# The attention over picked keys, three steps later within a tile

## The chip, the cores and the metric

The kernel runs on one core of one Trainium2 chip. The metric is the device time of one execution in microseconds (us); the time before is the median of three runs. One more execution was recorded by the hardware profiler, and every row below comes from that one.

## The reference

A batch of 4 sequences of 512 rows with 256 features, all in fp32, goes through two layers: attention (4 heads), experts (64, four per row, and shared ones), a second attention, and a linear layer. The change is in the second attention, once for each tile of 128 rows:

```python
h = jnp.einsum('bsd,fd->bsf', xn, W1)
pair = jax.nn.relu(h[:, :, None, :] - h[:, None, :, :] + b1)          # 128 features of each pair of rows
pair = jax.nn.relu(jnp.einsum('bijf,gf->bijg', pair, W2) + b2)        # 64 features
sim = jnp.einsum('bijg,og->bijo', pair, W3)[..., 0] + b3[0]           # one similarity per pair
sim = sim.at[:, diag, diag].set(0.0)
_, top_idx = jax.lax.top_k(sim, k_sparse)                             # the best 51 of 512 keys
scores = scores + mask[:, None, :, :]                                 # all other keys are masked
attn = jax.nn.softmax(scores, axis=-1)                                # 32 heads of 2 dimensions
ao = jnp.einsum('bhij,bhjd->bhid', attn, v)
```

## The kernel before, in words

The part around the change is `pairwise_attention`. There are 16 tiles of 128 rows, and each tile has 16 steps; a step does 8 rows against the 512 keys of their sequence, so the loop has 256 steps. Four engines work at it together:

- The first layer of a pair is one instruction per row of a step: VectorE does five or six of the eight (`first_layer`, L1286), ScalarE the others (`first_layer_on_scalar`, L1564). They write `unit1`, which has four buffers, so VectorE's step t waits until TensorE's products of step t - 4 are complete (the wait at L1284).
- TensorE does `second_layer` (L1717) into `spre` in two halves of a step, and `third_layer` (L1727), which adds the similarities of the step up in `ssims`. The profile has 32 matmul records of L1717 and 8 of L1727 per step. ScalarE turns `spre` into `unit2` between them (`second_unit`, L1570), half by half, and once per tile it takes the sums off (`take_sim`, L1576).
- A tile's search needs its complete sums, so it is done one tile later (`found = n - 1`) on VectorE. It has seven rounds: each finds the eight best keys (`find_best`, L1296 and L1298) and, ahead of the next round, strikes them out (`drop_best`, L1302). `ROUND_AT` says at which step of the tile each round stands. Round 0 also clears the diagonal (L1292).
- Each round releases eight indirect DMAs on GpSimd (L1174; three in the last round, 51 in all), each of which gathers one key and value row for each of the 128 rows of the tile into `got`, two tiles' buffers in turn. The first gather of a search waits for VectorE's use of that buffer two tiles back (`USED`).
- Two tiles later (`keys_of = n - 2`) VectorE does the attention over the keys picked, in pieces that stand between the rows of the first layer: `ask`, `weigh_near_keys` (L1325), `add_near_dims` (L1331), `weigh_far_keys` (L1336), `add_far_dims` (L1344), `find_peak` (L1349), `take_peak_off` (L1353). ScalarE then does the exps of the near keys (`weights_of_keys`, L1580) and of the last ones (`weights_of_last_keys`, L1585; it waits until `weigh_values` is through, as both use one PSUM region). VectorE goes on with `add_up_near` (L1358), `weigh_values` (L1366), `add_up_last` (L1362), `weigh_last_values` (L1371), `mix_values` (L1381) and `normalise` (L1385), of which the last four stand in the tile after (`values_of = n - 3`).

The order is written out by hand. `between(ve, n, u, late)` is called twice in VectorE's step u of tile n: with `late` false behind the first three rows of the first layer, and with `late` true behind the fourth. Behind the 16 tiles VectorE finishes tile 13, searches tile 15 in one go, and then closes: attention of the tiles 14 and 15 and the last linear layer, group by group.

Of the kernel before, what the change touches and what calls it, by code (L numbers as in the profile page):

```python
# [20 lines left out]
TILES = N // P  # L21
# [989 lines left out]
def pairwise_attention(k):  # L1011
# [30 lines left out]
    with ExitStack() as local:  # L1042
# [409 lines left out]
                                    op1=ALU.mult).then_inc(closing, n.up())  # L1452
            assert n.now() == closing_before(g + 1)

        ROUND_AT = (5, 6, 9, 10, 11, 14, 15)

        def between(ve, n, u, late):

            values_of, keys_of, found = n - 3, n - 2, n - 1
            if 0 <= values_of < TILES:  # L1460
                if u == 0 and not late:
                    weigh_values(ve, values_of, 1)
                elif u == 3 and not late:
                    add_up_last(ve, values_of)
                    weigh_last_values(ve, values_of)
                elif u == 3:
                    mix_values(ve, values_of)
                elif u == 4 and not late:
                    normalise(ve, values_of)
            if 0 <= found < TILES:  # L1470
                if u == ROUND_AT[0] and late:
                    clear_diagonal(ve, found)
                if u in ROUND_AT:
                    r = ROUND_AT.index(u)
                    if not late and r:
                        drop_best(ve, found, r - 1)
                    elif late:
                        find_best(ve, found, r)
            if 0 <= keys_of < TILES:
                if u == 4 and not late:  # L1480
                    ask(ve, keys_of)
                    weigh_near_keys(ve, keys_of, 0)
                elif u == 4:
                    weigh_near_keys(ve, keys_of, 1)
                elif u == 5 and not late:
                    add_near_dims(ve, keys_of)
                elif u == 7 and late:
                    weigh_far_keys(ve, keys_of)
                    add_far_dims(ve, keys_of)
                elif u == 8 and not late:  # L1490
                    find_peak(ve, keys_of)
                elif u == 8:
                    take_peak_off(ve, keys_of)
                elif u == 13 and not late:
                    add_up_near(ve, keys_of)
                elif u == 13:
                    weigh_values(ve, keys_of, 0)

        @block.vector
        def _(ve):  # L1500
# [10 lines left out]
            for n in range(TILES):  # L1511
                for u in range(STEPS):
# [15 lines left out]
                    ahead(ve, n * STEPS + u)  # L1528
                    for j in second[1:]:
                        first_layer(ve, n * STEPS + u, j)  # L1530
            weigh_values(ve, TILES - 3, 1)
            finish_keys(ve, TILES - 3)
            ve.wait_ge(products, 2 * END)
            ve.memset(late_flat[KW:KW + 1, 0:1024], 1.0).then_inc(placed, 1)
            clear_diagonal(ve, TILES - 1)
# [121 lines left out]
        def _(act):  # L1657
# [10 lines left out]
            for t in range(END):  # L1668
                n, u = divmod(t, STEPS)
                for h in range(2):  # L1670
                    second_unit(act, t, h)
                    for j in ON_SCALAR[(t + LEAD) % len(ON_SCALAR)][h]:
                        first_layer_on_scalar(act, t + LEAD, j)
                for b in range(1, B):
                    if t == SPREAD_AT[b]:
                        take_roots(act, b)
                    if t == TURN_AT[b]:
                        take_xt(act, b)
                    if t == QKV_AT[b]:
                        take_h(act, b)  # L1680
                if u == 0 and n:
                    take_sim(act, n - 1)
                if u == 8 and n >= 2:
                    weights_of_keys(act, n - 2)
                if u == 14 and n >= 2:
                    weights_of_last_keys(act, n - 2)
            take_sim(act, TILES - 1)
            keep_ao(act, 0)
# [240 lines left out]
```

## Time and profile before

| | |
|---|---|
| median of 3 runs | 2554.56 us (2540.4 to 2564.9) |
| the profiled execution | 2547.89 us, span 2546.2 us |
| granted TensorE clock, mean | 0.889 of full speed |
| TensorE matmul busy | 1957.1 us, 77% |
| VectorE busy | 1405.2 us, 55% |
| ScalarE busy | 1235.4 us, 49% |
| GpSimd busy | 1033.5 us, 41% |

The span is the time from the first to the last instruction of the profiled execution; the time of the execution is 1.7 us longer. Busy shares are means over the stages, of which the loop over 256 steps (some 547 to 2396 us) is the longest. "Idle before" is the time an engine stood still ahead of an instruction, with what ended it; "issue" means that nothing the profile shows was waited for, and "remote" that the profile found no releaser.

### The profile page before, as it was taken

Reading aid. Unit: us, or ns where it says so; the run is one execution under the profiler, and the core shown is the slowest. Engines: PE = TensorE matmul, PEld = TensorE weight load, DVE = VectorE, ACT = ScalarE, POOL = GpSimd, SP = SyncE. Lnnn points to the kernel's source line nnn. Section 1 sums busy time; section 2 is a strip of 40 time slices with the busy share of each in tenths; the row PEclk is TensorE's granted clock in tenths of the full one; section 3 lists DMA queues with packets and bytes.
Section 4 is the critical chain, followed back from the end, with each engine's and each line's share of the span. In section 5 each row is a group of like instructions: output and inputs, shape, how many; then the busy total and the mean of one; then the engine's idle time right before and its main releaser. Section 6 shows DMA issues by size and latency. Waiting matters only on the chain.

```text
span 2546.2 us, 35266 instructions
## 1 busy us (share of the span) xinstructions
PE 1957.1 (77%) x13179; PEld 742.9 (29%) x13179; DVE 1405.2 (55%) x3070; ACT 1235.4 (49%) x1749; POOL 1033.5 (41%) x1077
## 2 busy tenths in 40 slices
PE   7986399958878778796878787787978688786735
PEld 4444266612223222131222122221223122221213
DVE  5674133457546456474746465664746465654625
ACT  4551013337556547373646466563745456563412
POOL 0004617573344352525353534525253534526350
PEclk9998699969999889798989899997989899998956
DMA  8003459831111010101010101101010111101110
GB/s 303 33 8 111 137 158 368 305 89 49 30 37 30 24 38 16 42 17 38 25 35 23 37 26 29 35 19 42 19 38 27 35 27 29 35 20 42 27 46 25
DMA packets 101321, 157.37 MB, mean 62 GB/s; under 512 B 23968, under 2 KB 70304, under 8 KB 101152
## 3 DMA queue, kind: packets, MB, share of 16 engines
q0 software_dynamic: 39488, 92.87, 12.4%
q1 hardware_dynamic: 44256, 45.47, 5.5%
q10 hardware_dynamic: 17408, 16.78, 1.9%
q8 instruction: 106, 1.74, 0.3%
q14 instruction: 63, 0.52, 0.1%
HBM read 109.94 MB, written 45.09 MB: 61 GB/s over the span
## 4 chain that ended last, share of the span: by engine, by line
PE 49%; another core or an unknown queue 21%; DVE 9%; issue 8%; ACT 6%; POOL 1%; DMA 0%; ACTq 0%; DVEq 0%; POOLq 0%
PE spre L1717 31%; PE ssims L1727 6%; ACT sunit L1570 4%; DVE sunit L1286 3%; PE ebank L915 3%; PE ebank L855 2%; ACT sunit L1564 2%; PE ebank L929 2%; PE ebank L902 1%; PE ebank L866 1%; DVE w1raw L1381 1%; DVE wqkraw L1298 1%; PE spre L1813 1%; DVE wqkraw L1296 1%
## 5 line engine op out<-in xcount | busy, mean ns | idle before, releaser
L1717 PE MATMUL spre<-sunit,w2t 128*32 128x512 f32 x8192 | 1179.0, 637 | 338.7 <-issue 140.5
L1174 POOL DMA_INDIRECT sgot<-kv_rows,wqkraw x816 | 802.5, 983 | 1039.9 <-DVE wqkraw L1298 772.6
L1286 DVE TENSOR_SCALAR sunit<-hneg,hplus 128x512 f32<-128x512 f32 x1344 | 584.0, 487 | 738.5 <-remote 473.8
L1570 ACT ACTIVATE sunit<-spre,b 128x1024 f32<-128x1024 f32 x512 | 570.6, 1115 | 822.0 <-remote 615.9
L1717 PEld LDWEIGHTS spre<-sunit,w2t 128*32 128x32 f32 x8192 | 346.6, 115 | 1110.3 <-issue 835.5
L1564 ACT ACTIVATE sunit<-hneg,hplus 128x512 f32<-128x512 f32 x704 | 483.0, 714 | 0.0
L1727 PE MATMUL ssims<-sunit,bands 128*32 128x512 f32 x2048 | 395.1, 615 | 45.1 <-issue 40.5
L1727 PEld LDWEIGHTS ssims<-sunit,bands 128*32 128x32 f32 x2048 | 94.8, 113 | 282.2 <-issue 269.5
L1152 POOL DMA_INDIRECT sgot<-slot_out,slot x64 | 71.6, 1118 | 57.4 <-DVE x L1184 21.0
L833 ACT ACTIVATE epxt<-ebank 128x512 f32<-128x512 f32 x64 | 38.2, 598 | 99.2 <-DVE eyout L810 46.3
L641 POOL DMA_INDIRECT slot_rows<-rows,slot x64 | 64.0, 1000 | 45.5 <-DVE slot L709 26.3
L866 PE MATMUL ebank<-eswd,ehid 128*128 128x256 f32 x128 | 33.9, 414 | 56.4 <-issue 56.4
L650 POOL DMA_DIRECT2D exin<-slot_rows x64 | 46.7, 731 | 74.5 <-PE ebank L902 72.5
L616 POOL MEMSET ebefore<- 128x128 f32 x1 | 0.2, 205 | 185.9 <-POOLq L220 185.9
L826 ACT ACTIVATE esg<-ebank 128x512 f32<-128x512 f32 x16 | 9.6, 598 | 128.5 <-PE ebank L855 90.5
L915 PE MATMUL ebank<-epxt,ewgu 128*64 128x128 f32 x1024 | 70.0, 279 | 2.1 <-issue 1.6
L803 DVE TENSOR_TENSOR ephid<-ebank,epsg 128x128 f32<-128x128 f32 x64 | 18.7, 292 | 85.3 <-ACT epsg L840 62.8
L353 DVE TENSOR_REDUCE a0negpeak<-a0scores 128x1 f32<-128x512 f32 x64 | 43.9, 687 | 39.6 <-PE a0scores L483 39.6
L915 PEld LDWEIGHTS ebank<-epxt,ewgu 128*64 128x64 f32 x1024 | 54.9, 136 | 13.4 <-issue 13.4
L1381 DVE TENSOR_REDUCE w1raw<-sprod 128x64 f32<-128x3328 f32 x16 | 57.7, 3609 | 0.1
L406 ACT ACTIVATE a0wt<-a0turn 128x512 f32<-128x512 f32 x64 | 38.3, 601 | 39.5 <-PE a0turn L491 39.5
L791 DVE TENSOR_TENSOR ehid<-ebank,esg 128x512 f32<-128x512 f32 x16 | 11.0, 691 | 80.6 <-remote 47.7
(274 smaller groups left out, 1720.6 us busy)
## 6 DMA issues: line engine op xcount, KB each, us to landing
slot_rows<-blank SPq DMA_DIRECT2D x4, 4096.0 KB, 27.3
ewgu<-gate_up SPq DMA_DIRECT2D x128, 128.0 KB
exin<-slot_rows POOLq DMA_DIRECT2D x64, 256.0 KB
slot_out<-eyout ACTq DMA_DIRECT2D x64, 256.0 KB
sgot<-kv_rows,wqkraw POOLq DMA_INDIRECT x816
ewd<-L_ffn_wd SPq DMA_DIRECT2D x40, 64.0 KB
x<-L_attn_x SPq DMA_DIRECT2D x4, 512.0 KB, 4.6
out<-sunit SPq DMA_DIRECT2D x3, 512.0 KB, 2.9
```

The source lines that it names most:

```text
L641: pool.indirect_dma_start(out=xs[:, :], out_offset=bass.IndirectOffsetOnAxis(ap=slot[:, t, j:j + 1], axis=0), in_=rows[:, t, :], in_offset ...
L855: mm = pe.matmul(bank[:, dst, :], w[:, h, c, :], xt[:, c, b * S:(b + 1) * S], start=c == 0, stop=c == C - 1)
L866: mm = pe.matmul(bank[:, SHARED_OUT + j // 2, (j % 2) * D:(j % 2) * D + D], hid[:, u % 2, j * P:(j + 1) * P], swd[:, h, :], start=h == 0 a ...
L915: mm = pe.matmul(bank[e * FE:(e + 1) * FE, GATE_BANKS[m % 2], z * P:(z + 1) * P], wgu[:, r, e, z, c, :], pxt[:, m % 2, e, c, :], start=c = ...
L1152: pool.indirect_dma_start(out=back[:, t % BACK, j, :], out_offset=None, in_=k.slot_out[:, :], in_offset=bass.IndirectOffsetOnAxis(ap=k.slo ...
L1174: pool.indirect_dma_start(out=got[:, n % 2, key, :], out_offset=None, in_=k.kv_rows[n // TB][:, :], in_offset=bass.IndirectOffsetOnAxis(ap ...
L1286: ve.tensor_scalar(out, a, c, 0.0, ALU.add, ALU.max).then_inc(on_vector, 1)
L1381: ve.tensor_reduce(mixed, by_head(prod[:, :, :, :]), AX.XY, ALU.add).then_inc(attend, 1)
L1564: act.activation(out, a, ACT.Relu, bias=c).then_inc(on_scalar, 1)
L1570: act.activation(unit2[:, t % 2, 2 * h:2 * h + 2, :], pre[:, h, :, :], ACT.Relu, bias=b2[:, 0:1]).then_inc(hidden, 1)
L1717: mm = pe.matmul(pre[32 * g:32 * g + 32, h, c % 2, :], k.w2t[:, 32 * (g % 2):32 * (g % 2) + 32], unit1[:, t % R, 2 * c + g // 2, :], start ...
L1727: mm = pe.matmul(simp[32 * c:32 * c + 32, :], bands[:, 32 * u:32 * u + 32], unit2[:, t % 2, c, :], start=u == 0, stop=u == STEPS - 1, skip ...
```

## The change

VectorE's pieces of the attention over picked keys are called at other steps. Query and near keys go from step 4 to 7, the near sum over dimensions from 5 to 8, the far keys from 7 to 8, the peak and its subtraction from 8 to 10. The sum of the near weights goes from step 13 to step 0 of the next tile, the two halves of the near values from steps 13 and 0 to step 1, the last weights and values stay at step 3 but stand later in it, the mix goes from 3 to 4 and the norm from 4 to 5. Rounds 3 and 4 of the search go from steps 10 and 11 to 11 and 12. On ScalarE the near exp goes from step 8 to 11 and the last one from 14 to 15. Behind the loop the rest of tile 13 is longer accordingly.

```diff
-        ROUND_AT = (5, 6, 9, 10, 11, 14, 15)
+        ROUND_AT = (5, 6, 9, 11, 12, 14, 15)
...
                 if u == 0 and not late:
-                    weigh_values(ve, values_of, 1)
-                elif u == 3 and not late:
+                    add_up_near(ve, values_of)
+                elif u == 1:
+                    weigh_values(ve, values_of, int(late))
+                elif u == 3 and late:
                     add_up_last(ve, values_of)
                     weigh_last_values(ve, values_of)
-                elif u == 3:
+                elif u == 4 and not late:
                     mix_values(ve, values_of)
-                elif u == 4 and not late:
+                elif u == 5 and not late:
                     normalise(ve, values_of)
...
-                if u == 4 and not late:
+                if u == 7 and not late:
                     ask(ve, keys_of)
                     weigh_near_keys(ve, keys_of, 0)
-                elif u == 4:
+                elif u == 7:
                     weigh_near_keys(ve, keys_of, 1)
-                elif u == 5 and not late:
+                elif u == 8 and not late:
                     add_near_dims(ve, keys_of)
-                elif u == 7 and late:
+                elif u == 8:
                     weigh_far_keys(ve, keys_of)
                     add_far_dims(ve, keys_of)
-                elif u == 8 and not late:
+                elif u == 10 and not late:
                     find_peak(ve, keys_of)
-                elif u == 8:
+                elif u == 10:
                     take_peak_off(ve, keys_of)
-                elif u == 13 and not late:
-                    add_up_near(ve, keys_of)
-                elif u == 13:
-                    weigh_values(ve, keys_of, 0)
...
-            weigh_values(ve, TILES - 3, 1)
-            finish_keys(ve, TILES - 3)
+            mix_keys(ve, TILES - 3)
...
-                if u == 8 and n >= 2:
+                if u == 11 and n >= 2:
                     weights_of_keys(act, n - 2)
-                if u == 14 and n >= 2:
+                if u == 15 and n >= 2:
                     weights_of_last_keys(act, n - 2)
```

## Rows read from the trace of the kernel before

**Rows 1.** The costliest groups: busy us, mean ns of one, idle before.

```profile
L1717 PE MATMUL spre<-sunit,w2t 128*32 128x512 f32 x8192 | 1179.0, 637 | 338.7 <-issue 140.5
L1174 POOL DMA_INDIRECT sgot<-kv_rows,wqkraw x816 | 802.5, 983 | 1039.9 <-DVE wqkraw L1298 772.6
```

**Rows 2.** Line L1576, odd tiles: duration ns, first and last start.

```profile
L1576 ACT ACTIVATE wfraw<-ssims,b x8: 677/693/705, 774.6 to 2396.0; 128x512 f32<-128x512 f32 x8
```

**Rows 3.** TensorE in order of time, two undisturbed steps: start us, us.

```profile
1000.00 3.64 PE L1717 MATMUL spre<-sunit,w2t 128*32 128x512 f32 x32
...
1004.30 3.64 PE L1717 MATMUL spre<-sunit,w2t 128*32 128x512 f32 x32
```

**Rows 4.** Stretches: us, then PE, PEld, DVE, ACT, POOL busy (instructions), PEclk, DMA, GB/s.

```profile
1000.00:1017.20 17.20, 17.20 (x165) 6.33 (x161) 16.96 (x29) 16.57 (x22) 0.00 (x0) 1.00 0.00 1
...
1017.50:1042.30 24.80, 17.86 (x100) 4.50 (x96) 16.02 (x33) 8.61 (x12) 15.96 (x16) 0.82 0.16 43
1044.30:1078.50 34.20, 22.55 (x94) 4.61 (x86) 9.06 (x23) 6.73 (x9) 22.91 (x24) 0.70 0.17 47
1092.80:1111.10 18.30, 12.85 (x96) 4.89 (x92) 10.31 (x23) 8.33 (x11) 10.95 (x11) 0.93 0.15 40
1139.60:1174.90 35.30, 22.67 (x128) 5.27 (x120) 17.94 (x37) 10.73 (x14) 24.03 (x24) 0.88 0.16 45
1177.80:1202.50 24.70, 16.48 (x99) 3.70 (x95) 8.44 (x21) 8.77 (x11) 15.82 (x16) 0.91 0.16 43
1212.30:1230.70 18.40, 14.74 (x108) 3.63 (x100) 10.37 (x23) 8.75 (x12) 11.06 (x11) 1.00 0.15 40
...
693.50:707.50 14.00, 10.89 (x87) 3.31 (x90) 9.11 (x29) 5.68 (x7) 7.73 (x8) 0.94 0.21 58
707.50:732.00 24.50, 14.92 (x95) 3.94 (x91) 8.44 (x22) 7.58 (x10) 15.60 (x16) 0.92 0.16 44
```

**Rows 5.** What ended GpSimd's idle time ahead of L1174: us, times.

```profile
  DVE wqkraw L1298: 772.6, 46
```

**Rows 6.** GpSimd in order of time, three gathers: start us, us, idle before.

```profile
1044.30 0.95 POOL L1174 DMA_INDIRECT sgot<-kv_rows,wqkraw  x1 [6.27 <-DVE wqkraw L1298]
...
1054.46 0.94 POOL L1174 DMA_INDIRECT sgot<-kv_rows,wqkraw  x1 [0.30 <-issue]
...
1092.79 1.03 POOL L1174 DMA_INDIRECT sgot<-kv_rows,wqkraw  x1 [18.56 <-DVE wqkraw L1298]
```

**Rows 7.** VectorE in order of time, steps 9 to 11 of one tile.

```profile
1043.34 0.69 DVE L1298 FIND_INDEX8 wqkraw<-wqkraw,wfraw 128x8 uint32<-128x512 f32 x1
...
1045.25 1.28 DVE L1286 TENSOR_SCALAR sunit<-hneg,hplus 128x512 f32<-128x512 f32 x3 [0.84 <-PE spre L1717]
...
1055.65 1.30 DVE L1286 TENSOR_SCALAR sunit<-hneg,hplus 128x512 f32<-128x512 f32 x3 [6.26 <-remote]
...
1058.88 0.69 DVE L1298 FIND_INDEX8 wqkraw<-wqkraw,wfraw 128x8 uint32<-128x512 f32 x1
```

**Rows 8.** Groups of instructions by line, VectorE: busy us, mean ns of one, idle before.

```profile
L1366 DVE TENSOR_TENSOR sprod<-sgot,sbeside 128x1216 f32<-128x1216 f32 x32 | 45.5, 1429 | 0.0
...
L1349 DVE TENSOR_REDUCE sbeside<-sprod 128x32 f32<-128x1664 f32 x16 | 30.2, 1889 | 0.8 <-DVE sprod L1344 0.8
L1353 DVE TENSOR_TENSOR sprod<-sprod,sbeside 128x1664 f32<-128x1664 f32 x16 | 30.0, 1876 | 0.1
```

**Rows 9.** ScalarE and VectorE in order of time, end of the loop.

```profile
2390.39 0.59 ACT L1585 ACTIVATE sbeside<-sprod 128x448 f32<-128x448 f32 x1
...
2393.67 1.11 ACT L1570 ACTIVATE sunit<-spre,b 128x1024 f32<-128x1024 f32 x1 [0.60 <-PE spre L1717]
...
2391.02 0.63 DVE L1362 TENSOR_REDUCE blank<-sbeside 128x32 f32<-128x448 f32 x1 [16.24 <-ACT sbeside L1585]
...
2393.21 3.62 DVE L1381 TENSOR_REDUCE w1raw<-sprod 128x64 f32<-128x3328 f32 x1
...
2398.30 0.29 DVE L1292 TENSOR_TENSOR wfraw<-wfraw,sbeside 128x128 f32<-128x128 f32 x1
```

## The prediction

> **What bounds the kernel now.** I read the profile in four steps. The costliest groups say which stage matters: the pairwise network of the second attention, whose matmuls (L1717) are busy for 1179.0 us, and whose 816 gathers (L1174) for 802.5 us [rows 1]. Second, the length of a tile: ScalarE takes the similarity sums off once per tile, for the odd tiles from 774.6 (tile 1) to 2396.0 (tile 15) [rows 2]. 14 tiles take 1621.4 us, 115.8 us each. A tile has 16 steps. Third, what a step costs undisturbed: TensorE starts one at 1000.00 and the next at 1004.30 [rows 3], with 32 + 8 matmul records each. Sixteen such steps are 68.8 us, so 47 us of each tile are something else.
>
> What that is, the stretches show [rows 4], and this is the view to look at longest. Where GpSimd issues nothing (1000 to 1017.2) TensorE gets through 165 records in 17.2 us. From 1044.3 to 1078.5, beside 24 gathers, it gets through 94 in 34.2 us, while VectorE is busy for 9.1 us and ScalarE for 6.7 us: nobody computes. I take a record at 4.30/40 = 0.1075 us and call the rest of a stretch lost. Each stretch runs from the first gather of a burst to about 4 us behind its last, as TensorE recovers only then.
> - Gathers of rounds 0 and 1 in one burst: 24.8 - 100 x 0.1075 = 14.1 us lost. Rounds 2 to 4 in one: 34.2 - 10.1 = 24.1. Rounds 5 and 6: 18.3 - 10.3 = 8.0. Sum 46.2 for this tile.
> - The next tile has rounds 0 to 2 in one: 35.3 - 13.8 = 21.5; rounds 3 and 4: 24.7 - 10.6 = 14.1; 5 and 6: 18.4 - 11.6 = 6.8. Sum 42.4.
>
> Both are close to the 47 us. So the bound is GpSimd's 51 gathers per tile, one each 1.25 us (0.94 and 0.30 idle [rows 6]), not by their own time but because TensorE crawls beside them. The loss isn't proportional to their number: a burst of 16 costs 14.1, one of 24 costs 24.1, one of 11 costs 8.0, each about its own length less 6 us. The first 6 us of a burst are nearly free. **It is the number of bursts that counts**: the same 51 gathers in four bursts instead of three should lose some 6 us less.
>
> In the first search (of tile 0, beside steps without attention over keys) the gathers of round 2 do stand alone: 14.0 - 87 x 0.1075 = 4.6 us lost, then rounds 3 and 4 with 24.5 - 10.2 = 14.3 [rows 4]. That is 18.9 for what costs 24.1 in one burst. Over the run GpSimd waited 46 times for VectorE's search [rows 5]: three bursts a tile. Of the 14 searches of tiles 1 to 14, eight are of the kind 16-24-11 (as the one whose middle burst starts at 1044.30 [rows 6]) and six of the kind 24-16-11.
>
> **The change, part by part.** *Rounds 3 and 4 of the search go from steps 10 and 11 to 11 and 12, and the peak comes to step 10.* VectorE may begin a step when TensorE has finished the products of the step four before. Before: step 9 finds round 2 by 1044.0, step 10 begins at 1045.25, and step 11 begins at 1055.65 and finds round 4 by 1059.6 [rows 7]. Round 2's gathers last from 1044.3 to 1054.3, round 3 is found long before, so the next gather starts at 1054.46 with 0.30 idle [rows 6] and the burst goes on. After: step 10 loses a round, some 2.2 us (a maximum, an index and a replacement at 0.7 each, by the 3.9 us of step 11 from 1055.65 to 1059.6 less four rows of the first layer at 1.28/3 [rows 7]), and gains the peak, 1.89 + 1.88 = 3.8 us [rows 8]. It ends near 1051. Step 11 needs the products of step 7, which came for 1055.65; from there it is the same 3.9 us to the end of the find, so 1059.6. From 1054.3 to 1059.9 GpSimd has nothing: a gap of 5 us, and TensorE recovers. Where the products come early, step 11 starts at 1051 and finds by 1055, a gap under 1 us that may not help; but then round 4, at step 12, needs the products of step 8, which a crawling TensorE does not deliver before round 3's gathers end. So the break comes either behind round 2 (16, 8, 16, 11 gathers) or behind round 3 (16, 16, 8, 11). By the rows the first loses 14.1 + 4.6 + 14.3 + 8.0 = 41.0 us; the second, at the same prices, 14.1 + 14.1 + 4.6 + 8.0 = 40.8. Against 46.2 that is 5.2 us less, against 42.4 it is 1.4 less: (8 x 5.2 + 6 x 1.4)/14 = 3.6 us a tile, 50 us in 14 tiles. The unknown is what a gap is worth. Its bounds: nothing (all tiles as before), or 6 us in every tile, 84 us in all.
>
> *The work on keys goes from steps 4 to 8 to steps 7 to 10; sums, values, mix and norm go behind step 16.* Nothing is added or removed; each instruction keeps its operands. VectorE's steps 14 to 20, counted on into the next tile, take about 4.3, 4.7, 3.4, 4.9, 2.1, 4.7 and 5.6 us, by five or six first-layer rows at 0.4 us [rows 7], 1.43 for each near product or sum [rows 8], 3.62 for the mix, 0.63 and 1.12 for the last weights [rows 9]. The sum is 29.7 against 7 x 4.3 = 30.1 us of TensorE. With a lead of up to four steps VectorE's work is hidden under TensorE there; without that lead the excess of single steps over 4.3 us (0.4 + 0.6 + 0.4 + 1.3) would cost 2.7 us a tile. Now the mix and the near keys stand at steps 3 and 4, just ahead of round 0; after the change round 0 comes some 0.6 step earlier, which moves the first burst, not its loss. It does make it unlikely that round 2, which needs the products of step 5, still joins rounds 0 and 1, so I expect no 24-16-11 tiles.
>
> *Exps.* ScalarE's near exp goes from step 8 to 11, the far one from 14 to 15. ScalarE is busy for 16.57 of 17.2 us where TensorE is undisturbed [rows 4]; the far exp (0.59 us [rows 9]) stays in such a step and costs what it did. VectorE's sum of the last weights now has four steps between it and its exp, not five: with its lead full it waits about 1 us for it, at a point where it is ahead. Nothing, or 1 us a tile if the lead is used up.
>
> *Waits on other queues.* GpSimd's first gather of a search waits for VectorE's use of the same buffer two tiles back, at step 3 both before and after, two steps ahead of the search; all that is queued behind it are the other gathers. SyncE has nothing in this stage. Cost nothing.
>
> *The tail* pays. Before, the far exp of tile 13 is at 2390.39, inside the last but one step, and VectorE's chain from L1362 on begins at 2391.02 and ends with the mix (2393.21, 3.62 us) and a short norm at 2397.1, just ahead of the last search at 2398.30 [rows 9]. After, that exp stands behind the last eviction, which ends at 2394.8 (2393.67 + 1.11), so it ends at 2395.4. The chain of 6.1 us ends at 2401.5 and, with the same 1.2 us to the search, that starts at 2402.7, 4.4 us later. The 51 gathers of tile 15 follow it, so nothing hides this. The near sum and both near products are done before. +4.4 us; bounds 0 and 6.
>
> *Sum*: -50 + 4.4 = -45 us. The profiled execution took 2547.9 us (span 2546.2), 6.7 us under the median of the three runs, so 2503 for it and 2554.6 - 45 = 2510 for the median.
>
> **A page against the rows.** The stretch from 1044.3 to 1078.5 shows TensorE at a third of its pace beside gathers [rows 4]. The Trainium skill, page "SBUF — State Buffer", section "Who interferes with whom", says that "DMA never contends with a compute engine". By that rule the loss would belong to something else that merely goes with the rounds, and dividing the bursts would give back nothing. This is the second rival below.
>
> **The rivals.** (1) *No new gap.* A gap under 1 us is no recovery, or round 3 is found in time after all, and round 4 joins too: bursts stay 16-24-11, 46.2 a tile. For it: step 11 can end its find within 11 us of round 2's. Tiles of the cheaper kind then lose 3.8 us: between 6 x 3.8 = +23 and 0, plus the tail: 2559 to 2582, middle 2568. (2) *Not the bursts.* The loss goes with the number of gathers, or with something outside them: +4.4 us alone, 2559. Against it: VectorE is busy for only 9.1 us of the 34.2 in question. (3) *Slower by a merger.* Round 4, one step later, moves towards round 5, which needs only the products of step 10. If VectorE begins step 14 before the last gather of rounds 3 and 4 starts, they make one burst of 27: 24.1 + 3 x 1.25 = 27.9 us instead of 14.3 + 8.0. The tile then loses 14.1 + 4.6 + 27.9 = 46.6 against a mean of (8 x 46.2 + 6 x 42.4)/14 = 44.6: 14 x 2.0 + 4.4 = +32 us, 2587. Against it: GpSimd is idle for 18.56 us ahead of rounds 5 and 6 [rows 6], and one step is 4.3.
>
> **How the numbers follow.** The forecast has 0.58 (its own range 2474 to 2540), the first rival 0.20, the second 0.10, the third 0.12. A change of 1% is 25 us, about what can be told here, as the three runs themselves lie within 25 us. Under 2529 lies nearly all of the forecast: faster 0.54. Within 1% lie its rest, the second rival and most of the first: 0.33. Above 2580 are the merger and the end of the first: 0.13. The range, 2474 (84 us saved, the tail paid) to 2576, leaves out the merger and the end of the first rival.
>
> **What would show it.** Right: gaps of 2 to 6 us between the gathers of rounds 2 and 3, or 3 and 4; some 60 waits of GpSimd for VectorE's search instead of 46; a tile of about 112 us by the taking off of the sums; an undisturbed step still 4.30 us; the last search about 4 us further behind the last eviction. Wrong: three bursts a tile; or four bursts and the same 115.8 us, so that the first 6 us aren't free behind a short gap; or steps 0 to 4 above 4.30 us, so that VectorE's lead is used up.

## The result, and the profile after

| | before | after |
|---|---|---|
| median of 10 runs each, us | 2544.12 (2529.03 to 2564.9) | 2472.05 (2460.32 to 2484.96) |
| the profiled execution, us | 2547.89, span 2546.2 | 2474.22, span 2472.5 |
| granted TensorE clock, mean | 0.889 | 0.884 |

The kernel after takes 0.9711 of the time before (95% interval 0.9678 to 0.9743): 72 us less. The prediction said 45 less. The first three runs of before had a median of 2554.56; over ten runs it is 2544.12. One of the ten runs of `e2_moves_only` below took 3215.59 us at a mean granted clock of 0.549, a slow state that its ratio leaves out.

The lines have moved by three: the second layer is L1714, the third L1724, `take_sim` L1573, the far exp L1582. First the costliest groups of after, the counterpart of [rows 1]: busy us, mean ns of one, idle before.

```profile
L1714 PE MATMUL spre<-sunit,w2t 128*32 128x512 f32 x8192 | 1165.0, 636 | 315.4 <-issue 122.2
L1174 POOL DMA_INDIRECT sgot<-kv_rows,wqkraw x816 | 801.7, 983 | 955.9 <-DVE wqkraw L1298 699.7
```

Nearly nothing changed in what the engines do: the same instructions with nearly the same durations. What went is idle time: TensorE's ahead of L1717 or L1714 from 338.7 to 315.4 us, GpSimd's ahead of L1174 from 1039.9 to 955.9. The length of a tile, by the line that takes the sums off (duration ns, first and last start us), against [rows 2]:

```profile
L1573 ACT ACTIVATE wfraw<-ssims,b x8: 679/688/704, 777.1 to 2308.5; 128x512 f32<-128x512 f32 x8
```

(2308.5 - 777.1)/14 = 109.4 us against 115.8, so 6.4 us less per tile and 90 us in 14 tiles. What ended GpSimd's idle time ahead of the gathers, against [rows 5]:

```profile
  DVE wqkraw L1298: 699.7, 63
```

63 waits for the search instead of 46: about four bursts a tile instead of three. The next view is the stretches, each from the first gather of a burst to 4 us behind its last, as in [rows 4]: us, then PE, PEld, DVE, ACT, POOL busy (instructions), PEclk, DMA, GB/s. The first four rows are one tile, the last four the next.

```profile
1229.80:1254.20 24.40, 15.80 (x104) 4.28 (x100) 14.22 (x28) 9.29 (x12) 15.52 (x16) 0.81 0.16 44
1258.80:1283.60 24.80, 19.46 (x120) 4.42 (x113) 12.38 (x25) 10.56 (x14) 15.93 (x16) 0.93 0.15 43
1285.60:1310.10 24.50, 14.64 (x116) 4.66 (x112) 10.68 (x27) 11.84 (x16) 16.00 (x17) 0.86 0.17 44
1309.60:1317.60 8.00, 8.00 (x80) 2.58 (x76) 7.30 (x14) 7.14 (x10) 3.04 (x3) 0.99 0.10 27
1338.00:1362.40 24.40, 15.18 (x104) 4.12 (x100) 14.17 (x28) 9.25 (x12) 15.53 (x16) 0.90 0.17 43
1367.10:1381.30 14.20, 11.09 (x92) 3.35 (x88) 9.99 (x19) 9.04 (x12) 7.87 (x9) 0.89 0.14 38
1381.10:1406.00 24.90, 15.93 (x120) 4.27 (x116) 9.43 (x24) 10.22 (x14) 16.02 (x16) 0.84 0.16 43
1407.20:1425.50 18.30, 14.91 (x108) 4.07 (x104) 10.39 (x22) 9.25 (x12) 10.91 (x11) 0.86 0.15 40
```

At 0.1075 us a record, the first tile loses 13.2, 11.9, 12.0 and nothing in bursts of 16, 16, 16 and 3 gathers; the next loses 13.2, 4.3, 12.0 and 6.7 in bursts of 16, 8, 16 and 11. The same count over the bursts of tiles 2 to 14, each stretch cut where the next burst begins, gives this table. A burst here is a series of gathers without a pause of 1 us or more:

| kernel | bursts of a tile (number of such tiles) | lost in them, us |
|---|---|---|
| before | 16-24-11 (7) | 44.5 |
| before | 24-16-11 (6) | 41.2 |
| **before, mean** | | **43.0** |
| after | 16-8-16-11 (6) | 36.2 |
| after | 16-16-16-3 (3) | 37.0 |
| after | 16-8-24-3 (3) | 37.8 |
| after | 16-16-19 (1) | 41.6 |
| **after, mean** | | **37.2** |

By this count the bursts explain 5.8 of the 6.2 us by which these 13 tiles became shorter (115.9 to 109.7). The count takes in records that were already under way when a stretch began (165 in the undisturbed 17.2 us, where 160 start), some 0.5 us a stretch, and after has more stretches. With the starts alone, 44.4 became 39.6, 4.8 us less. Either way the bursts are most of it.

How a gap comes about is read in order of time. GpSimd in the first of the two tiles (start us, us, idle before): round 3's last gather, round 4's first, and round 6's first.

```profile
1278.45 0.95 POOL L1174 DMA_INDIRECT sgot<-kv_rows,wqkraw  x1 [0.30 <-issue]
...
1285.72 1.02 POOL L1174 DMA_INDIRECT sgot<-kv_rows,wqkraw  x1 [6.32 <-DVE wqkraw L1298]
...
1309.75 0.94 POOL L1174 DMA_INDIRECT sgot<-kv_rows,wqkraw  x1 [3.80 <-DVE wqkraw L1298]
```

And VectorE there: step 12 could not begin before 1281.71, as TensorE owed it the products of step 8, and found round 4 at 1284.77 + 0.69.

```profile
1281.71 1.28 DVE L1286 TENSOR_SCALAR sunit<-hneg,hplus 128x512 f32<-128x512 f32 x3 [11.89 <-remote]
...
1284.77 0.69 DVE L1298 FIND_INDEX8 wqkraw<-wqkraw,wfraw 128x8 uint32<-128x512 f32 x1
```

The end of the loop, against [rows 9], in order of time on both engines:

```profile
2306.21 1.11 ACT L1567 ACTIVATE sunit<-spre,b 128x1024 f32<-128x1024 f32 x1 [0.60 <-PE spre L1714]
2307.22 0.58 ACT L1582 ACTIVATE sbeside<-sprod 128x448 f32<-128x448 f32 x1
...
2307.84 0.62 DVE L1362 TENSOR_REDUCE blank<-sbeside 128x32 f32<-128x448 f32 x1 [10.65 <-ACT sbeside L1582]
...
2310.00 3.62 DVE L1381 TENSOR_REDUCE w1raw<-sprod 128x64 f32<-128x3328 f32 x1
...
2315.09 0.29 DVE L1292 TENSOR_TENSOR wfraw<-wfraw,sbeside 128x128 f32<-128x128 f32 x1
```

The last search starts 2315.09 - 2307.32 = 7.8 us behind the last eviction, where it was 2398.30 - 2394.78 = 3.5: 4.3 us more. The whole account of the profiled executions: from the first to the last second-layer matmul 96 us less, 8 us more ahead of it, 14 us more behind it. Of the 14, 4.3 are this chain; 9 lie behind the last gather, where the code is the same. From the start of the last gather to the end it was 83 us in before, and 87 to 95 us in the other kernels with the picked gathers, and I did not find out why. The start of the loop also differs, 547 us in before and 549 to 555 in the others, with the same code ahead of it.

### The profile page after: what moved, and what is told of

It reads as the page before. It is cut to its first block, busy times and chain, and to the rows that moved or that the text cites. A ratio compares the mean times of both kernels' runs of the same rounds, so it can differ in the third digit from the quotient of the medians.

```text
span 2472.5 us, 35266 instructions
## 1 busy us (share of the span) xinstructions
PE 1909.1 (77%) x13179; PEld 749.0 (30%) x13179; DVE 1407.0 (57%) x3070; ACT 1236.0 (50%) x1749; POOL 1032.5 (42%) x1077
## 4 chain that ended last, share of the span: by engine, by line
PE 49%; another core or an unknown queue 18%; DVE 9%; issue 8%; ACT 7%; POOL 1%; DVEq 0%; DMA 0%; ACTq 0%; POOLq 0%
PE spre L1714 31%; PE ssims L1724 6%; DVE sunit L1286 3%; ACT sunit L1567 3%; PE ebank L915 3%; ACT sunit L1561 2%; PE ebank L855 2%; PE ebank L929 2%; PE ebank L902 2%; PE ebank L866 1%; PE spre L1810 1%; DVE w1raw L1381 1%; DVE wqkraw L1298 1%; DVE wqkraw L1296 1%
## 5 line engine op out<-in xcount | busy, mean ns | idle before, releaser
L1714 PE MATMUL spre<-sunit,w2t 128*32 128x512 f32 x8192 | 1165.0, 636 | 315.4 <-issue 122.2
L1174 POOL DMA_INDIRECT sgot<-kv_rows,wqkraw x816 | 801.7, 983 | 955.9 <-DVE wqkraw L1298 699.7
L1714 PEld LDWEIGHTS spre<-sunit,w2t 128*32 128x32 f32 x8192 | 349.5, 114 | 1071.3 <-issue 812.3
L1724 PE MATMUL ssims<-sunit,bands 128*32 128x512 f32 x2048 | 365.3, 628 | 24.0 <-issue 21.4
L1724 PEld LDWEIGHTS ssims<-sunit,bands 128*32 128x32 f32 x2048 | 94.3, 115 | 216.6 <-issue 207.3
L641 POOL DMA_INDIRECT slot_rows<-rows,slot x64 | 63.2, 988 | 46.6 <-DVE slot L709 27.4
L866 PE MATMUL ebank<-eswd,ehid 128*128 128x256 f32 x128 | 32.1, 398 | 64.6 <-DVE x L774 60.6
L353 DVE TENSOR_REDUCE a0negpeak<-a0scores 128x1 f32<-128x512 f32 x64 | 43.9, 687 | 39.6 <-PE a0scores L483 39.6
L791 DVE TENSOR_TENSOR ehid<-ebank,esg 128x512 f32<-128x512 f32 x16 | 11.0, 691 | 86.2 <-remote 44.5
L915 PEld LDWEIGHTS ebank<-epxt,ewgu 128*64 128x64 f32 x1024 | 54.8, 136 | 13.2 <-issue 13.2
L406 ACT ACTIVATE a0wt<-a0turn 128x512 f32<-128x512 f32 x64 | 38.3, 601 | 39.6 <-PE a0turn L491 39.6
```

The lines of the kernel that those rows point to most:

```text
L641: pool.indirect_dma_start(out=xs[:, :], out_offset=bass.IndirectOffsetOnAxis(ap=slot[:, t, j:j + 1], axis=0), in_=rows[:, t, :], in_offset ...
L866: mm = pe.matmul(bank[:, SHARED_OUT + j // 2, (j % 2) * D:(j % 2) * D + D], hid[:, u % 2, j * P:(j + 1) * P], swd[:, h, :], start=h == 0 a ...
L915: mm = pe.matmul(bank[e * FE:(e + 1) * FE, GATE_BANKS[m % 2], z * P:(z + 1) * P], wgu[:, r, e, z, c, :], pxt[:, m % 2, e, c, :], start=c = ...
L1174: pool.indirect_dma_start(out=got[:, n % 2, key, :], out_offset=None, in_=k.kv_rows[n // TB][:, :], in_offset=bass.IndirectOffsetOnAxis(ap ...
L1714: mm = pe.matmul(pre[32 * g:32 * g + 32, h, c % 2, :], k.w2t[:, 32 * (g % 2):32 * (g % 2) + 32], unit1[:, t % R, 2 * c + g // 2, :], start ...
L1724: mm = pe.matmul(simp[32 * c:32 * c + 32, :], bands[:, 32 * u:32 * u + 32], unit2[:, t % 2, c, :], start=u == 0, stop=u == STEPS - 1, skip ...
```

## The experiments

"Tile" is (last - first start of the `wfraw` activation)/14, as in [rows 2]. Medians and ratios to the kernel before are from runs side by side; where no ratio stands, it was one run.

| kernel | us | ratio, 95% | tile, us |
|---|---|---|---|
| `e1_rounds_only` | 2482.26 | 0.9748 (0.9693 to 0.9803) | 110.9 |
| `e2_moves_only` | 2561.09 | 1.0053 (1.0025 to 1.0081) | 115.6 |
| `e3_no_gathers` | 1890.09 | | 68.7 from tile 3 on |
| `e7_from_sync` | 1894.05 | | 68.7 from tile 3 on |
| `e8_plain_on_gpsimd` | 1889.77 | | 68.7 from tile 3 on |
| `e6_merged` | 2665.04 | | 122.5 |
| `e4_paced_rounds` | 2271.53 | 0.8898 (0.8832 to 0.8964) | 97.2 |
| `e5_paced_threes` | 2069.99 | 0.8063 (0.8012 to 0.8115) | 81.7 |
| `e11_paced_sixes` | 2077.3 | 0.8142 (0.8100 to 0.8184) | 83.5 |
| `e9_before_threes` | 2036.84 | 0.7977 (0.7935 to 0.8019) | 79.8 |
| `e10_paced_halves` | 2000.69 | 0.7845 (0.7806 to 0.7883) | 77.9 |
| `e12_before_halves` | 2019.83 | 0.7849 (0.7819 to 0.7879) | 79.3 |

### The two parts of the change alone

**`e1_rounds_only`** is before with the new `ROUND_AT`, **`e2_moves_only`** is after with the old one:

```diff
# e1, on before
-        ROUND_AT = (5, 6, 9, 10, 11, 14, 15)
+        ROUND_AT = (5, 6, 9, 11, 12, 14, 15)
# e2, on after
-        ROUND_AT = (5, 6, 9, 11, 12, 14, 15)
+        ROUND_AT = (5, 6, 9, 10, 11, 14, 15)
```

> The kernel before with only rounds 3 and 4 of the search at steps 11 and 12; the attention pieces stay where they were. Theory A (the number of gather bursts counts; each new gap gives back some 5 to 6 us): step 10 is now empty, so round 3 is often still in time and the break comes ahead of round 4; the kinds that had rounds 0 to 2 in one burst keep that. 3.3 to 4 bursts a tile, a tile of 111 to 114 us against 115.8, 25 to 65 us saved. Theory B (the gain is from taking VectorE's heavy pieces out of the steps ahead of the search, the bursts only follow): within 15 us of before.

> The changed kernel with rounds 3 and 4 back at steps 10 and 11: only the attention pieces are moved. Theory A: rounds 2, 3 and 4 follow each other closely (step 10 then holds a round and the peak, and is the only step that is late), so three bursts of 16, 24 and 11 gathers in most tiles, a tile of 114 to 116 us, the whole within 25 us of before. Theory B: most of the 72 us are saved here.

The releasers of GpSimd's idle time, e1 and then e2:

```profile
  DVE wqkraw L1298: 700.4, 53
```

```profile
  DVE wqkraw L1298: 791.3, 46
```

Theory A was borne out in both. In e1, 7 of the 13 tiles have four bursts and lose 36.3 us in them (six are 16-16-8-11), the other six keep 24-16-11 at 40.9. In e2 all 13 are 16-24-11, at 43.6. So the later rounds bring the fourth burst, and the moved pieces keep round 2 from joining rounds 0 and 1. Alone, the second does nothing for the time: the burst that was 24 becomes 16, and the next grows from 16 to 24 in exchange. e2 is half a per cent slower; the longer end of the loop is a part of that. Together they give four bursts in 12 of 13 tiles. The rounds carry most of the gain: the intervals of e1 and after overlap, and that of e1 reaches 0.9803, so e1 alone may be worth a little less than 2%.

### Is it the gathers, and what of them

**`e3_no_gathers`** leaves the gathers of tiles 2 to 15 out (VectorE's waits ask for the first use of each buffer only, so it reads the keys of tiles 0 and 1 again). **`e7_from_sync`** has SyncE bring a plain block of the same shape (always the first 128 rows), released by the same rounds, in place of each of those gathers, and VectorE's first piece waits for all 51; **`e8_plain_on_gpsimd`** has GpSimd do so.

```diff
# e3, on after (and the waits accordingly)
-            for n in range(TILES):
+            for n in range(2):
# e8, on after
                     for e in range(COUNTS[r]):
                         key = 8 * r + e
+                        if n >= 2:
+                            pool.dma_start(got[:, n % 2, key, :], k.kv_rows[n // TB][0:P, :]).then_inc(gathered[n % 2][r], 16)
+                            continue
# e7, on after, GpSimd's gathers as in e3, on SyncE, for n in range(2, TILES), r in range(ROUNDS)
+                    sp.wait_ge(search, n * SEARCH + 3 * r + 3)
...
+                        sp.dma_start(got[:, n % 2, 8 * r + e, :], k.kv_rows[n // TB][0:P, :]).then_inc(brought[n % 2], 16)
```

> The changed kernel without the gathers of tiles 2 to 15: the attention of those tiles reads the keys and values gathered for tiles 0 and 1. Searches, waits and all other work stay. Theory A (TensorE crawls because of the gathers): a tile takes 69 to 75 us, no stretch in which TensorE waits for nothing named, 1800 to 1900 us in all. A cause outside the gathers (search, attention pieces, the page's rule that a transfer never contends with an engine): a tile keeps 100 us or more; only the last tile's chain of gathers, 64 us, goes.

> The changed kernel; for tiles 2 to 15 SyncE issues, round by round at the same points, 51 plain transfers of the same size and shape (128 rows of 512 bytes, always the first 128 rows, so keys and values are not the picked ones), and GpSimd issues none. The near keys wait for all 51. If the transfers themselves make TensorE crawl: 100 us a tile or more. If GpSimd's making of the descriptors does: 69 to 75 us a tile, 1800 to 1950 us in all.

> The changed kernel; for tiles 2 to 15 GpSimd issues plain transfers of the same shape (the first 128 rows, not the picked ones) in the place of the indirect gathers. If descriptors made by GpSimd are what counts, picked rows or not: bursts as before and 100 us a tile or more, unless each transfer is much cheaper to issue. If only the indirect kind does it: 69 to 75 us a tile.

All three have tiles of 68.7 us, 16 undisturbed steps. e8 in the costliest groups (busy us, mean ns of one, idle before), and one of its tiles as a stretch:

```profile
L1175 POOL DMA_DIRECT2D sgot<-kv_rows x714 | 423.9, 602 | 516.9 <-DVE wqkraw L1301 492.8
...
L1177 POOL DMA_INDIRECT sgot<-kv_rows,wqkraw x102 | 100.2, 983 | 146.5 <-DVE wqkraw L1301 118.5
```

```profile
1000.00:1068.70 68.70, 68.70 (x644) 25.20 (x640) 66.44 (x137) 64.18 (x80) 30.72 (x52) 1.00 0.18 50
```

GpSimd issues its 51 transfers in this tile at 0.6 us each, they bring the same 64 KB each (50 GB/s over the whole tile; the long bursts of before have 43 to 47 within them, [rows 4]), and TensorE is busy without a break. In e7 the DMA issues show what SyncE does, with 2.0 us to landing:

```profile
sgot<-kv_rows SPq DMA_DIRECT2D x714, 64.0 KB, 2.0
```

So it is neither the number of bytes nor GpSimd issuing DMAs as such: what makes TensorE crawl is the **indirect** kind, whose source rows are picked by an index per partition. VectorE's search is still there in all three, and costs nothing. Whether it is the reading of the indices, what GpSimd does for such a gather, or the fetching of rows that lie apart, these runs do not tell.

### What a burst costs

**`e6_merged`** puts the rounds in consecutive steps:

```diff
-        ROUND_AT = (5, 6, 9, 11, 12, 14, 15)
+        ROUND_AT = (5, 6, 7, 8, 9, 10, 11)
```

> The changed kernel with the rounds of the search at seven steps in a row, 5 to 11, so that bursts merge. Number of bursts: two or three bursts a tile with 51 gathers, a loss of 64 less 2 or 3 times 6 us = 46 to 52 us a tile, a tile of 115 to 121 us, 2550 to 2640 us in all. If the number of gathers sets the loss: 109 us a tile and 2470 us as in the changed kernel.

Its `wfraw` line, and two stretches of one tile, with 32 and with 19 gathers:

```profile
L1573 ACT ACTIVATE wfraw<-ssims,b x8: 677/684/689, 787.9 to 2503.2; 128x512 f32<-128x512 f32 x8
```

```profile
1169.90:1215.00 45.10, 24.18 (x110) 5.83 (x102) 17.41 (x36) 8.72 (x11) 31.25 (x32) 0.71 0.18 47
1219.50:1248.10 28.60, 18.05 (x100) 4.33 (x96) 13.51 (x28) 9.30 (x12) 18.67 (x19) 0.88 0.17 44
```

122.5 us a tile, a little over what I expected, with the same 51 gathers in two or three bursts. Over all tiles of before, after, e1, e2 and e6, a burst of 3 gathers loses 0 us on average, one of 8 about 4, of 11 7, of 16 13, of 24 21 to 24, of 32 34. At 1.25 us a gather the length of the burst less 6 us would be 4, 7.8, 14, 24 and 34. The rule of the prediction holds over this range, within 3 us.

There is one exception, and it says what a gap must be. In three tiles of e6 a burst of 8 follows one of 24 after 1.4 to 2.7 us of idle time, and loses 12.7 us instead of 4. GpSimd there, the last gather of the 24 and the first of the 8, and the stretch of the 8:

```profile
1440.27 0.95 POOL L1174 DMA_INDIRECT sgot<-kv_rows,wqkraw  x1 [0.30 <-issue]
1442.65 0.95 POOL L1174 DMA_INDIRECT sgot<-kv_rows,wqkraw  x1 [1.43 <-DVE wqkraw L1298]
```

```profile
1442.70:1456.90 14.20, 7.61 (x12) 1.28 (x15) 1.97 (x5) 0.55 (x1) 7.67 (x8) 0.50 0.15 38
```

Twelve records in 14.2 us, at a granted clock of 0.50, 1.2 GHz: this burst has no free 6 us. The clock alone is not the reason, since the third of these bursts lost 12.2 us at 0.86. Part of the 12.7 is TensorE's recovery from the 24, whose stretch ends early here; but the two together lose 34.6 to 35.7 us, as much as 32 gathers in a row. So behind a long burst a gap of 1.4 us restores nothing, while behind the 3.8 us ahead of round 6 in after a burst of 3 lost nothing.

The granted clock falls beside long bursts, and that could have been a rival: that the loss is the clock's. The stretches speak against it. Two bursts of 16 in e2 stand at 1.00 and at 0.77, and both lose 12.9 us (108 and 107 records):

```profile
1133.80:1158.30 24.50, 16.28 (x108) 4.29 (x104) 15.50 (x31) 8.75 (x12) 15.54 (x16) 1.00 0.15 44
1713.40:1737.80 24.40, 17.60 (x107) 4.82 (x103) 15.02 (x29) 9.33 (x12) 15.43 (x16) 0.77 0.15 44
```

### Letting the gathers go by TensorE's progress

If the first 6 us of a burst are nearly free, GpSimd should gather in small portions all through the tile. The keys are used a tile after the search, so a wait of GpSimd itself can spread the gathers (`summed` counts the steps whose third layer is done, `products` the half steps of the second layer):

```diff
# e4, on after: per round
+                    if n < TILES - 1:
+                        pool.wait_ge(summed, (n + 1) * STEPS + 4 + 2 * r - r // 6)
# e5, on after, and e9, on before: three or four gathers per step
                         key = 8 * r + e
+                        mark = 4 + key * STEPS // KEEP
+                        if n < TILES - 1 and (n + 1) * STEPS + mark <= END:
+                            pool.wait_ge(summed, (n + 1) * STEPS + mark)
# e11, on after: six or seven per two steps, otherwise as e5
+                        mark = 4 + 2 * (key * STEPS // (2 * KEEP))
# e10, on after, and e12, on before: one or two per half step
+                        mark = 2 * (n + 1) * STEPS + 8 + key * 2 * STEPS // KEEP
+                        if n < TILES - 1 and mark <= 2 * END:
+                            pool.wait_ge(products, mark)
```

> The changed kernel, and GpSimd waits ahead of each round's gathers for TensorE's third layer of step 4, 6, 8, 10, 12, 14 and 15 of the tile, so that no two rounds follow each other without a gap as long as TensorE crawls. Theory A: five bursts of 8 and one or two at the end, 4.6 us lost in each of 8 and 7.5 in the last 11: 6 x 4.6 + 1 = 29 to 31 us a tile, a tile of 98 to 101 us against 109.4, 120 to 160 us less than the changed kernel. If the loss goes with the number of gathers: a tile of 109 us or more, as gathers only come later.

> As the paced kernel before, but in groups of three (sometimes four) gathers, one group per step of TensorE from step 4 of the tile to step 3 of the next. A group lasts 3.8 to 5.0 us, under the 6 us that were free at the start of each burst, and a step 4.3 us, so the gaps are under 1 us until TensorE falls behind. If a gap of under 1 us is enough for a new start: some 70 to 78 us a tile, 1950 to 2050 us in all. If only gaps of 2 us and more are: TensorE falls behind until the groups are that far apart, 3.8 + 2 us or more each, 95 to 105 us a tile, about the paced kernel's 2272 us. If neither helps: over 105 us a tile.

e4 parts most of the rounds (8-8-8-8-8-11 in seven of the 13 tiles): 97.2 us a tile, and bursts of 8 mostly lose 3 to 5 us, about as a round alone does in after (2 to 5). Two of them in a row, as stretches; the granted clock is 1.00, so the 2.9 and 3.7 us lost here are lost at the full 2.4 GHz:

```profile
1208.80:1221.20 12.40, 10.54 (x88) 2.83 (x80) 7.77 (x19) 8.16 (x11) 8.01 (x9) 1.00 0.14 42
1221.20:1233.50 12.30, 10.54 (x80) 3.06 (x80) 8.46 (x14) 7.42 (x11) 7.91 (x9) 1.00 0.15 44
```

e5, meant as groups of three, has 81.7 us a tile. Its pauses, some 12 a tile and mostly of 1 to 2 us, stand behind 3 to 10 gathers, as some groups run together. The 81.7 lie between my two cases, "a gap of under 1 us is enough" (70 to 78) and "only 2 us and more" (95 to 105), so both missed. A tile is 13.0 us above 68.7, where before was 47.1.

> The kernel after the change, the gathers let go in eight groups of six or seven, one per two steps of TensorE (8.6 us at full pace; such a group takes GpSimd 7.5 to 8.8 us). First theory, by my prices (a burst of 8 costs 4.6 us, one of 16 14.1, so one of 6.4 about 2.7, and the gap is only what TensorE's loss makes it): 68.8 + 8 x 2.7 = 90 us per tile, 2190 us; between the groups of three (81.7) and the single rounds of eight (97.2). Rival (the gaps are too short to count, so it is one long burst): over 100 us per tile, over 2330 us.

> The kernel after the change, GpSimd's gathers spread still finer: each waits for a half step of TensorE's second layer (halves counted, 51 gathers over 32 halves from step 4 on), so one or two gathers per half step of 2.15 us. Two gathers take 2.5 us of GpSimd, so at full pace hardly any gap is left between groups. First theory (a gather group is nearly free if a real gap stands before it, since the first gathers of a burst cost TensorE little): without gaps the gathers form long bursts again and the tile goes back up, over 90 us, 2190 us or more. Rival (what counts is only how many gathers fall to each step of TensorE, however they are grouped): as with groups of three, 80 to 84 us per tile, 2050 to 2090 us. Second rival (the smaller the group the better): under 78 us per tile, under 2020 us.

> The kernel before the change, with the same waits of GpSimd ahead of each gather as in the run with groups of three (key e of a search not before step 4 + e*16/51 is summed up). First theory: the order of VectorE's pieces mattered only through the bursts it made; once the gathers are spread by their own waits, before and after the change are worth the same: 81.7 us per tile, and 4 us less behind the loop than with the order of after, so about 2059 us (2045 to 2080). Rival: with the bursts gone VectorE's load per step is next, and the order of before, with searches in steps 10 and 11 side by side and both halves of the near sums in step 13, is worse by at least 1 us per tile: over 2080 us. Second rival, the other way: the order of after is worse balanced, as it puts peak, two rounds and the near keys into steps 7 to 12: under 2045 us.

> The kernel before the change with the waits by half steps, so the fourth corner beside before, after and after with these waits. First theory (once the gathers are spread, the order of before is the better one by about 2 us per tile, as with groups of three: 79.8 against 81.7 us): about 76 us per tile and 4 us less behind the loop, 1970 us (1955 to 1985), the fastest of all. Rival (the 2 us belonged to where the groups of three happened to fall, not to the order): as after with these waits, 77.9 us per tile less the 4 us, 1997 us (1988 to 2005).

The `wfraw` lines of e11, e10 and e9, and a tile of e10 as a stretch:

```profile
L1576 ACT ACTIVATE wfraw<-ssims,b x8: 673/679/687, 744.4 to 1912.8; 128x512 f32<-128x512 f32 x8
```

```profile
L1576 ACT ACTIVATE wfraw<-ssims,b x8: 671/684/687, 738.3 to 1829.4; 128x512 f32<-128x512 f32 x8
```

```profile
L1579 ACT ACTIVATE wfraw<-ssims,b x8: 676/682/687, 743.4 to 1860.0; 128x512 f32<-128x512 f32 x8
```

```profile
1122.10:1200.00 77.90, 73.59 (x644) 23.66 (x648) 66.95 (x134) 63.15 (x80) 52.82 (x52) 1.00 0.17 44
```

e11 fell between: 83.5 us, cheaper than my prices for bursts of 6.4 made it (90). e10 took my first theory down. I had expected that portions of one or two, with hardly a gap between them, would run together and cost over 90 us a tile; it has 77.9, which is the second rival (under 78). In the row, 644 of TensorE's records fall into 77.9 us while GpSimd is busy for 52.8 of them, at a clock of 1.00. The portions do run together, but not for long. These are the gathers of e10 behind three pauses in a row; from the first to the second there are seven gathers, from the second to the third four:

```profile
1203.99 0.94 POOL L1177 DMA_INDIRECT sgot<-kv_rows,wqkraw  x1 [1.72 <-remote]
...
1214.44 0.94 POOL L1177 DMA_INDIRECT sgot<-kv_rows,wqkraw  x1 [1.00 <-PE spre L1717]
...
1221.55 0.94 POOL L1177 DMA_INDIRECT sgot<-kv_rows,wqkraw  x1 [1.99 <-issue]
```

Over the tiles 2 to 14 e10 has some 12 such pauses a tile, of 0.5 to 2 us, behind 1 to 8 gathers. So the rule can be tried on all kernels at once: every pause over 0.5 us ends a burst, and each burst longer than 6 us costs its length less 6. This is an estimate from GpSimd's rows of the tiles 2 to 14, beside what these tiles measured above 68.7 us:

| kernel | bursts a tile | by the rule, us | measured, us |
|---|---|---|---|
| `e6_merged` | 2.6 | 50.1 | 54.1 |
| before | 3.0 | 47.9 | 47.2 |
| `e2_moves_only` | 3.0 | 47.3 | 47.3 |
| `e1_rounds_only` | 3.6 | 44.4 | 42.2 |
| after | 4.3 | 41.1 | 41.0 |
| `e4_paced_rounds` | 5.8 | 32.1 | 28.5 |
| `e11_paced_sixes` | 8.0 | 20.4 | 14.9 |
| `e5_paced_threes` | 12.2 | 11.6 | 13.4 |
| `e9_before_threes` | 12.2 | 12.4 | 11.6 |
| `e10_paced_halves` | 12.1 | 9.2 | 9.6 |
| `e12_before_halves` | 13.0 | 6.2 | 11.1 |

It is off by up to 5.5 us a tile, but it does without a second theory for the small portions. Behind a long burst a pause of 1.4 us did nothing (e6); behind one to eight gathers pauses of 0.5 to 2 us do. What it is that builds up and drains stays open. It is not data still on the way: in before the transfers of the 24 gathers end with them, and TensorE takes another 4 us to come back with nothing moving. Stretches of 2 us of before, the last number GB/s:

```profile
1072.00:1074.00 2.00, 0.92 (x2) 0.13 (x1) 0.00 (x0) 0.00 (x0) 1.67 (x2) 0.50 0.24 66
...
1076.00:1078.00 2.00, 1.35 (x2) 0.23 (x2) 0.00 (x0) 0.00 (x0) 0.00 (x0) 0.50 0.00 0
1078.00:1080.00 2.00, 1.93 (x7) 0.58 (x10) 1.67 (x5) 1.83 (x3) 0.00 (x0) 0.50 0.00 0
1080.00:1082.00 2.00, 2.00 (x16) 0.93 (x12) 0.40 (x2) 2.00 (x3) 0.00 (x0) 0.70 0.00 0
```

e9 and e12 ask for the worth of the change itself once the gathers are spread. With groups of three the order of before is ahead (0.7977 against 0.8063, tile 79.8 against 81.7, in two different comparisons), which was the second rival of e9 and not its first theory. With half steps the two orders are level in the ratio (0.7849 and 0.7845), and the tile is shorter with the order of after (79.3 against 77.9). My first theory for e12, that the order of before is better by 2 us a tile, fell. Its rival was right that those 2 us went with where the groups of three happened to fall, but not with its 77.9 us a tile: 79.3 were measured. The rival's 1997 us were meant beside a before of 2550; in that comparison before had 2575.29, so the ratio is what to read. **With the gathers spread, no run shows a gain from the change**: one pair has it about 1% behind, the other level. The fastest versions, e10 and e12, take 0.785 of the time of before, and by the two ratios (0.7845/0.9711) 0.81 of the time of after.

## Why the prediction was right in its mechanism and wrong in its size

**The bound: right.** The loss beside the gathers is the bound: without the indirect gathers a tile of after takes 68.7 us (e3), the 16 undisturbed steps of the forecast (68.8), so the 41 us that after has above them belong to the gathers. An undisturbed step of before takes the same 4.30 us, so its 47 us do too. The second rival, that the loss lay elsewhere, is out. The rule named for it (the Trainium skill, page "SBUF — State Buffer", section "Who interferes with whom": DMA never contends with a compute engine) agrees with e7 and e8, plain transfers at 68.7 us a tile. For the indirect gathers the measurement decides against it: the same 16 steps took 115.8 us in before.

**The number of bursts: right.** Length less 6 us held from 3 to 32 gathers within 3 us a burst, and pacing brought the tile down to 77.9 us with the same 51 gathers.

**Where the break comes: right for the place, but only six of 13 tiles are of a forecast kind.** The gap is behind round 2 in nine of 13 tiles and behind round 3 in four, as forecast, and no tile has 24-16-11. But 16-16-8-11, the forecast's second kind, occurs in no tile. What I did not foresee is that round 4 often joins round 5, in 7 of 13 tiles. That is the beginning of the merger that the third rival feared. It stopped short: round 6 was not yet found when round 5's gathers were out, and stood alone. The feared burst of 27 became 24 or 16 and a burst of 3 that costs nothing, 37.0 or 37.8 us a tile, not 46.6. In one tile round 6 joined too (16-16-19, 41.6 us).

**The saving per tile: the step that failed.** The term was -3.6 us a tile, -50 in all: 5.2 for the tiles 16-24-11 and 1.4 for the tiles 24-16-11, from 46.2 and 42.4 to 41.0. Measured by the same count over 13 tiles, 43.0 became 37.2: 5.8 us (4.8 by the starts of records alone, and 6.2 by the length of the tiles). The new bursts were priced with the first search and the dearest tile: rounds 0 and 1 at 14.1, round 2 at 4.6, rounds 3 and 4 at 14.3, rounds 5 and 6 at 8.0 us. In the six tiles 16-8-16-11 of after they cost 13.3, 3.4, 13.1 and 6.6, 36.2 in sum and not 41.0. The prices of before were too high as well, but less so, 44.6 against 43.0, so the difference shrank to two thirds. My own rule gave the better number in one line, and the prediction has it only as the upper bound: one burst more is 6 us less per tile. I put the prices of single bursts in its place, and their errors went straight into a difference of two large sums.

**The range.** Its lower end, 84 us saved with the tail paid, was meant as the most that a new gap can give, 6 us in 14 tiles (2554.6 - 84 + 4.4 is 2475, not 2474). The tiles gave 6.4 each, 90 us, a little more than that bound. That 2472 came out under it is in part chance: the median of before is 10 us lower over ten runs (2544.12 against 2554.56), which the change has no part in. The ratio alone, 0.9711 of 2554.6, would be 2481. Chance does not touch the saving itself, 72 us for a forecast of 45.

**Steps 14 to 20, exps, waits of other queues: no cost seen.** In after the undisturbed steps are 4.30 us, and from tile 3 on steps 0 to 3 of every tile are among them.

**The tail: right.** 4.3 us measured for 4.4. In e2, where the bursts cost about what they did in before, it is part of the 0.5% that it is slower.

## What to carry to other kernels

When an engine crawls beside another's bursts, price the bursts by their number and length over all of them, not from one tile, and take the difference by the rule rather than between two sums of single prices. Then ask for the experiment that removes the cause: moving instructions of VectorE bought 2.9%, three lines that let GpSimd's gathers go by TensorE's progress bought 21.5% (e12). Spread indirect gathers in small portions over the matmuls they run beside (by half steps was the best of the four ways tried here); a wait on the engine that is disturbed is a natural clock for that.

## What the runs showed of the hardware

- An indirect gather of 128 rows of 512 bytes, 0.94 to 1.25 us of GpSimd for most, slows TensorE's matmuls of 128x512 in fp32 to less than a third of their pace in a series of 24 (94 records in 34.2 us, [rows 4], where 318 would fit), though the first 6 us cost nearly nothing; 32 of them in a row cost 34 us. In after, 16 records of the second layer (13 and 3), which take 1.7 us undisturbed, are spread over the time from 1275.87 to 1282.66 (start us, us, idle before):

```profile
1275.87 4.24 PE L1714 MATMUL spre<-sunit,w2t 128*32 128x512 f32 x13 [3.10 <-issue]
1280.91 1.75 PE L1714 MATMUL spre<-sunit,w2t 128*32 128x512 f32 x3 [0.81 <-issue]
```

- The idle time ahead of such matmuls mostly ends with "issue": the profile names nothing that they waited for. So this disturbance does not show as a wait.
- Plain transfers of the same 64 KB, from SyncE or from GpSimd, leave the same matmuls at full pace (68.7 us a tile in e7 and e8).
- The granted clock falls beside long series (0.71 in the stretch with 32 gathers), while it was 1.00 in the two stretches of e4 with 8 and 0.89 in that of after with 8. It falls less than the pace: 110 records in 45.1 us are a quarter of the undisturbed pace, at 0.71 of the clock. For bursts of 16 its share is too small to see (12.9 us lost at 1.00 and at 0.77); for the longest bursts, which all stand at a lower clock, it was not separated.
